# Rope attention scores contracted over 64 rows, two heads on the two halves of the array

**Profile.** How to read it: one execution, slowest core, us unless ns; L and a number is a source line. 1 busy time by engine, 2 the same in 40 slices (tenths; PEclk the granted TensorE clock), 3 DMA queues, 4 the chain that set the end, 5 groups by cost and what they waited for, 6 DMA issues and landing times. The chain is left out here.

```text
span 1713.1 us, 27187 instructions
## 1 busy us (share of the span) xinstructions
PE 1550.7 (91%) x9318; PEld 1114.7 (65%) x9318; DVE 942.3 (55%) x2345; ACT 813.3 (47%) x1935; POOL 551.0 (32%) x787
## 2 busy tenths in 40 slices
PE   5999999999999656799999999999999999998655
PEld 4776876877877433566766767667676676675433
DVE  2535535535546554566565565665656566644563
ACT  3345245245243231466566565665655656655240
POOL 0101101101101212455454454454553545433110
PEclk8899999999999756999999999999999999999666
DMA  5500000000000000000000000000000000000001
GB/s 163 120 2 0 0 0 0 0 0 0 0 0 1 1 0 7 0 2 1 1 0 0 0 0 0 0 0 0 0 0 0 0 0 0 0 1 1 1 1 49
DMA packets 17976, 14.95 MB, mean 9 GB/s; under 512 B 3536, under 2 KB 16272, under 8 KB 17424
## 3 DMA queue, kind: packets, MB, share of 16 engines
q1 hardware_dynamic: 16320, 13.32, 3.1%
q10 hardware_dynamic: 1616, 1.12, 0.2%
HBM read 10.25 MB, written 4.19 MB: 8 GB/s over the span
## 5 line engine op out<-in xcount | busy, mean ns | idle before, releaser
L1707 ACT ACTIVATE r_prob<-bank,r_ntop 128x512 f32<-128x512 f32 (+3 forms) x512 | 266.4, 524 | 292.7 <-DVE r_ntop L1800 291.8
L1800 DVE TENSOR_REDUCE r_ntop<-bank 128x1 f32<-128x512 f32 (+3 forms) x512 | 230.1, 484 | 263.3 <-PE bank L1618 260.6
L1616 PE MATMUL bank<-r_kT,r_qT 128*128 128x512 f32 (+3 forms) x1024 | 353.3, 453 | 3.5 <-ACT r_prob L1707 3.2
L1760 POOL TENSOR_SCALAR r_prob<-r_prob,r_inv 128x128 f32<-128x128 f32 (+3 forms) x512 | 262.4, 540 | 161.5 <-DVE r_inv L1809 160.7
L1741 POOL TENSOR_TENSOR r_turned<-r_byc,r_bys 128x512 f32<-128x512 f32 x128 | 162.5, 1277 | 300.1 <-DVE r_bys L1788 300.0
L1616 PEld LDWEIGHTS bank<-r_kT,r_qT 128*128 128x128 f32 x1024 | 156.6, 190 | 75.9 <-issue 56.9
L1630 PE MATMUL bank<-ident,r_prob 128*128 128x128 f32 x1280 | 193.1, 274 | 4.6 <-POOL r_prob L1760 2.3
L839 POOL TENSOR_TENSOR prob<-prob,inv 128x392 f32<-128x392 f32 x64 | 54.2, 851 | 406.9 <-DVE inv L900 406.9
L1630 PEld LDWEIGHTS bank<-ident,r_prob 128*128 128x128 f32 x1280 | 140.1, 140 | 21.6 <-ACT r_probT L1718 6.9
L1647 PE MATMUL bank<-r_probT,r_vals 128*64 128x512 f32 (+3 forms) x1024 | 152.0, 439 | 2.2 <-DVE r_probT L1818 2.2
L906 DVE COPY z<-bank 128x512 f32<-128x512 f32 x128 | 84.7, 682 | 99.9 <-PE bank L652 99.9
(11 more groups left out here) (227 smaller groups left out, 2533.7 us busy)
## 6 DMA issues: line engine op xcount, KB each, us to landing
out_dram<-x SPq DMA_DIRECT2D x8, 256.0 KB, 2.6
wqkv_sb<-in_L_attn_a_w_qkv_dram SPq DMA_DIRECT2D x1, 1536.0 KB, 7.8
wqkv_f<-in_L_attn_b_wqkv_dram SPq DMA_DIRECT2D x1, 1536.0 KB, 8.6
unmixed<-cmat SPq DMA_DIRECT2D x8, 128.0 KB, 3.1
wqkv_f<-unmixed SPq DMA_DIRECT2D x1, 1024.0 KB, 4.8
mixed<-wqkv_f SPq DMA_DIRECT2D x1, 1024.0 KB, 4.4
cmat<-mixed SPq DMA_DIRECT2D x8, 128.0 KB, 5.6
wo_sb<-in_L_attn_a_w_out_dram ACTq DMA_DIRECT2D x1, 512.0 KB, 7.6
```

The costliest lines, as they stand in the source:

```text
L1616: nc.tensor.matmul(dst[:, at:at + w], qT[:, p, t * P:(t + 1) * P], kT[:, e, p, 0:w], start=True, stop=False, skip_group_check=True)
L1707: ins = nc.scalar.activation(prob[:, p % 2, e, OFF[t]:OFF[t] + w], SB[sring.slot((p, n))][:, at:at + w], ACT.Exp, bias=ntop[:, p % 2, e, t ...
L1760: ins = nc.gpsimd.tensor_scalar(row, row, inv[:, p % 2, e, t:t + 1], 1.0, ALU.mult, ALU.mult)
L1800: ins = nc.vector.tensor_reduce(ntop[:, p % 2, e, t:t + 1], SB[sring.slot((p, n))][:, at:at + w], AX_X, ALU.max, negate=True)
```

**Timings so far.**

- median of the runs: 1706.33 us (1705.81 to 1714.82)
- the profiled execution, span: 1713.1 us
- PE busy: 1550.7 us (91%)
- PE weight loads: 1114.7 us (65%)
- VectorE (DVE) busy: 942.3 us (55%)
- ScalarE (ACT) busy: 813.3 us (47%)
- GpSimd (POOL) busy: 551.0 us (32%)
- score matmuls, line 1616: 353.3 us, 1024 records
- mask products, line 1618: 112.1 us, 512 records
- value products, line 1647: 152.0 us, 1024 records
- rope stage, 750 to 1060 us: PE busy 307.27 of 310 us, granted clock 1.00

**Computes.**

```python
q, k, v = (qkv[:, :, 0], qkv[:, :, 1], qkv[:, :, 2])
q = rope_alternate(q, pos)
k = rope_alternate(k, pos)
q = q / jnp.sqrt(jnp.float32(D))
logits = jnp.einsum('bqhd,bkhd->bhqk', q, k)
causal = jnp.where(jnp.tril(jnp.ones((s, s), dtype=bool))[None, None], 0.0, NEG_INF)
probs = jax.nn.softmax(logits + causal, axis=-1)
ctx = jnp.einsum('bhqk,bkhd->bqhd', probs, v).reshape(b, s, H * D)
return jnp.einsum('bsf,fh->bsh', ctx, wo)
```

**Patch.** The keys are held once. Each score matmul contracts over its own head's 64 partitions, so that the two heads use the two halves of the array's rows; they are issued in alternation, in pieces of at most 256 columns, each head into its own bank. The five fillings of a bank become three groups of two banks (query tile 3; tiles 2 and 0; tile 1), and each group begins when both banks are free. The mask is added in two products per head and tile, each over 64 rows. `STEP` has three places for scores in place of five. The clearing of the unused key halves, and the bf16 identity, go.

```diff
+    halves = np.zeros((P, 2, 2, P), np.float32)
+    for part in range(P):
+        for a in range(2):
+            r = a * DH + part % DH
+            halves[part, 0, a, r] = 1.0
+            halves[part, 1, a, :] = causal[r]
...
-        slot_ffn("ffn1", 0, False, load_angles, zero_keys, rope_xn)
+        slot_ffn("ffn1", 0, False, load_angles, rope_xn)
...
-            SBANK = [[(0, 3)], [(1, 3)], [(0, 2), (0, 0)], [(1, 2), (1, 0)], [(0, 1), (1, 1)]]
+            SROWS = [[3], [2, 0], [1]]
+            NS = len(SROWS)
+            CHUNK = 2 * P
...
-            STEP = ["s0", "s1", "v", "x", "s2", "t0", "s3", "t1", "q0", "t2", "q1", "s4", "t3", "q2", "t4"]
+            STEP = ["s0", "v", "x", "q0", "s1", "t0", "t1", "q1", "s2", "t2", "t3", "q2", "t4"]
...
-            sring = Ring(sem, "rope_scores", 2, [(p, n) for p in range(HP) for n in range(5)])
+            sring = Ring(sem, "rope_scores", 2, [(p, n, e) for p in range(HP) for n in range(NS) for e in range(2)])
...
                     def scores(b, p, n):
-                        sring.wait_empty(pe, (p, n), b)
+                        for e in range(2):
+                            sring.wait_empty(pe, (p, n, e), b)
+                        dst = [SB[sring.slot((p, n, e))] for e in range(2)]
+                        rows = [slice(e * DH, (e + 1) * DH) for e in range(2)]
                         at = 0
-                        dst = SB[sring.slot((p, n))]
-                        for e, t in SBANK[n]:
+                        for t in SROWS[n]:
                             w = (t + 1) * P
-                            nc.tensor.matmul(dst[:, at:at + w], qT[:, p, t * P:(t + 1) * P], kT[:, e, p, 0:w],
-                                             start=True, stop=False, skip_group_check=True)
-                            ins = nc.tensor.matmul(dst[:, at + t * P:at + w], ident16[:, :], causal16[:, :],
-                                                   start=False, stop=True, skip_group_check=True)
+                            for lo in range(0, w, CHUNK):
+                                hi = min(lo + CHUNK, w)
+                                for e in range(2):
+                                    nc.tensor.matmul(dst[e][:, at + lo:at + hi], qT[rows[e], p, t * P:(t + 1) * P],
+                                                     kT[rows[e], p, lo:hi], start=(lo == 0), stop=False,
+                                                     skip_group_check=True)
+                            for a in range(2):
+                                for e in range(2):
+                                    ins = nc.tensor.matmul(dst[e][:, at + t * P + a * DH:at + w],
+                                                           causal16[rows[e], 0, a, :], causal16[rows[e], 1, a, a * DH:P],
+                                                           start=False, stop=(a == 1), skip_group_check=True)
+                                    if a == 1 and t == SROWS[n][-1]:
+                                        sring.fill(ins, (p, n, e))
                             at += w
-                        sring.fill(ins, (p, n))
...
-                            for e in range(2):
-                                lo = e * DH
-                                ins = nc.scalar.activation(kT[lo:lo + DH, e, p0:p0 + HQ, t * P:(t + 1) * P],
-                                                           src[lo:lo + DH], ACT.Copy)
+                            ins = nc.scalar.activation(kT[:, p0:p0 + HQ, t * P:(t + 1) * P], src, ACT.Copy)
...
                     def maxima(b, p, n):
-                        sring.wait_full(dve, (p, n), b)
-                        at = 0
-                        for e, t in SBANK[n]:
-                            w = (t + 1) * P
-                            ins = nc.vector.tensor_reduce(ntop[:, p % 2, e, t:t + 1],
-                                                          SB[sring.slot((p, n))][:, at:at + w], AX_X, ALU.max, negate=True)
-                            at += w
-                        ins.then_inc(s_top[n], 1)
+                        for e in range(2):
+                            sring.wait_full(dve, (p, n, e), b)
+                            at = 0
+                            for t in SROWS[n]:
+                                w = (t + 1) * P
+                                ins = nc.vector.tensor_reduce(ntop[:, p % 2, e, t:t + 1],
+                                                              SB[sring.slot((p, n, e))][:, at:at + w], AX_X, ALU.max,
+                                                              negate=True)
+                                at += w
+                            ins.then_inc(s_top[n], 1)
```

More of the change, by code:

```diff
@@ L131, in hybrid_block @@
     c_rowmask = nc.inline_tensor(rowmask.reshape(P, -1), "c_rowmask").ap()
-    c_causal = nc.inline_tensor(causal.astype(np.float32), "c_causal").ap()
+    halves = np.zeros((P, 2, 2, P), np.float32)
[4 more added lines that the diff above has]
+            halves[part, 1, a, :] = causal[r]
+    c_halves = nc.inline_tensor(halves.reshape(P, -1), "c_halves").ap()
     c_rope = nc.inline_tensor(rope.reshape(N, -1).astype(np.float32), "c_rope").ap()
@@ L147, in hybrid_block @@
         ident = keep("ident", [P, P])
-        ident16 = keep("ident16", [P, P], BF16)
-        causal16 = keep("causal16", [P, P], BF16)
+        causal16 = keep("causal16", [P, 2, 2, P], BF16)
         power = keep("power", [P, 8])
@@ L399, in hybrid_block @@
                 fmask = tmp("fmask", [P, 2 * GROUP * 2 * KEYS])
-                fcausal = tmp("fcausal", [P, P])
+                fcausal = tmp("fcausal", [P, 4 * P])
                 s_w = sem("qkv_weights_loaded")
@@ L431, in _ @@
                         act.dma_start(fmask[:, :], c_rowmask).then_inc(s_const, 16)
-                        act.dma_start(fcausal[:, :], c_causal).then_inc(s_const, 16)
+                        act.dma_start(fcausal[:, :], c_halves).then_inc(s_const, 16)
                         act.dma_start(bias_row[:, :], b_out.rearrange("(a d) -> a d", a=1).broadcast_to([P, D]))\
@@ L519, in _ @@
                         dve.wait_ge(s_const, 64)
-                        dve.wait_ge(s_ident, 16)
                         nc.vector.tensor_copy(pick16[:, :], fpick[:, :])
                         nc.vector.tensor_copy(rowmask16[:, :, :].rearrange("p a k -> p (a k)"), fmask[:, :])
-                        nc.vector.tensor_copy(causal16[:, :], fcausal[:, :])
-                        nc.vector.tensor_copy(ident16[:, :], ident[:, :]).then_inc(s_cast, 1)
+                        nc.vector.tensor_copy(causal16[:, :, :, :].rearrange("p a b k -> p (a b k)"), fcausal[:, :])\
+                            .then_inc(s_cast, 1)
                     @block.gpsimd
@@ L956, in hybrid_block, with slot_ffn @@
         ffn_sems = {}
-        def slot_ffn(tag, run, last, load=None, beside=None, next_rows=None, normed=None):
+        def slot_ffn(tag, run, last, load=None, next_rows=None, normed=None):
             def sem_of(name):
@@ L1353, in _ @@
                         nc.gpsimd.memset(outv[:, :, :, :].rearrange("p a m d -> p (a m d)"), 0.0).then_inc(s_blocks, 1)
-                        if beside:
-                            pool.wait_ge(s_blocks, run * 2 + 2)
-                            beside(pool)
                         ynrm.pool_rstd(pool, run)
@@ L1450, in _ @@
                             sp.wait_ge(s_store, 16 * B)
-        kT = keep("r_kT", [P, 2, H // 2, N])
-        def zero_keys(pool):
-            for e in range(2):
-                lo = (1 - e) * DH
-                nc.gpsimd.memset(kT[lo:lo + DH, e, :, :].rearrange("p a n -> p (a n)"), 0.0).then_inc(s_keys, 1)
-                pool.wait_ge(s_keys, e + 1)
         rope_sb = keep("rope_sb", [P, TILES, 2, DH])
         s_rope = sem("rope_angles_loaded")
-        s_keys = sem("rope_keys_zeroed")
         def load_angles(sp):
@@ L1488, in hybrid_block @@
             qT = sb("r_qT", [P, HP, N])
+            kT = sb("r_kT", [P, HP, N])
             vals = sb("r_vals", [P, TILES, INNER])
@@ L1521, in hybrid_block @@
             s_turn = [sem(f"rope_turned{s}") for s in range(2)]
-            s_top = [sem(f"rope_top{n}") for n in range(5)]
+            s_top = [sem(f"rope_top{n}") for n in range(NS)]
             s_inv = sem("rope_inv")
@@ L1695, in keep_projected @@
                         else:
-                            for e in range(2):
-                                lo = e * DH
-                                ins = nc.scalar.activation(kT[lo:lo + DH, e, p0:p0 + HQ, t * P:(t + 1) * P],
-                                                           src[lo:lo + DH], ACT.Copy)
+                            ins = nc.scalar.activation(kT[:, p0:p0 + HQ, t * P:(t + 1) * P], src, ACT.Copy)
                         rring.free(ins, (u, k))
                     def exps(b, p, n):
-                        act.wait_ge(s_top[n], b * HP + (p + 1))
-                        at = 0
-                        for e, t in SBANK[n]:
```

(36 more changed lines are left out.)

**Estimate beforehand.** TensorE was taken as the bound in the rope stage: 1.8 us saved a pair less a wait of 0.9 or 1.3 us, over 64 pairs about 40 us, giving 1668 us, range 1625 to 1702.

**After the run.** New time over old: 1.0063, so slower.

| | median us | ratio to before, 95% interval |
|---|---|---|
| before | 1706.72 (1703.91 to 1714.82) | |
| after | 1717.77 (1709.56 to 1727.17) | 1.0063 [1.0043, 1.0083] |

What follows compares the result with a forecast made beforehand.

Steps and rivals of the forecast that it cites:

- the saving on TensorE: Score matmuls of each pair: the row halves overlap, scores with masks fall from 5.0 to 3.2 us, saving 1.8 us.
- the wait behind the second group: After tiles 2 and 0: chain 2.7 to 2.9 us against 2.0 us of TensorE work; waits 0.9 or 1.3 us.
- the net gain of 0.9 or 0.5 us a pair: Rope stage, each pair: the 1.8 us saved less the 0.9 or 1.3 us wait; times 64, about 40 us.
- the other two changes of group: The group changes other than from tiles 2 and 0 to tile 1: over 2.3 us of TensorE work, should hide.
- The rival that was named: Row halves don't overlap: scores stay 5.0 us, masks add 0.4, wait 0.9; 1.3 us a pair, 1790 us; slower given 0.12.

**Why the prediction was wrong.**

**The main cause.** The change takes 2.0 us a pair off TensorE's scores, 128 us in all, but it fills both heads' banks at the same moment and asks for both free before the next group. All of the two heads' maxima and exponentials then follow the group: 2.96 us pass from the end of the group of tiles 2 and 0 to the start of the next, while TensorE has 2.0 us of work for that stretch, or 1.6 us in half of the pairs. TensorE's idle time for exponentials is 59.8 us in the changed trace, against 2.1 us before. Three runs show that this chain sets the time of most pairs. With 0.6 us more on ScalarE inside it the kernel took 1762 us, 45 us more; with the same 0.6 us behind the first group, 1735 us (14 us more), and three of the four ordinary steps kept their 12.50 us; with tile 0 moved to the last group and two copies swapped between ScalarE and VectorE, which leaves TensorE's instructions as they are in number, it took 1666 us, 51 us less. The forecast had this wait in its sum; it missed because it put nearly everything else that takes back the saving at nothing.

**Right: the saving on TensorE.** The forecast was that two halves of the rows would overlap as the value products overlap two halves of the columns, and that a pair's scores would fall from 5.0 to 3.2 us with masks. They take 3.2 us; before they took 5.2, so the saving is 2.0 us and not 1.8.

**Right in size, not in its path: the wait behind the second group.** It was put at 0.9 us a pair and 1.3 us where the projection has no turning transposes. The trace shows idle times of 0.74 and 1.18 us, and since the profile counts idle time from the modelled end of the last matmul, from its start the numbers are close to the forecast: in one pair of the changed trace four transposes that started at 1006.07 would have let the next matmul start at 1006.5, and it started at 1007.40. The path was another, and that the length came out is partly luck. The forecast led through both heads' maxima and then the last head's exponentials. In the trace the second head's maxima are done at 1018.46, but its exponentials start only at 1018.74, when ScalarE is through with the first head's: the chain is one head's maxima, 0.8 us, and both heads' exponentials, 1.9 us, all on ScalarE.

**The step that failed: the net gain of 0.9 or 0.5 us a pair, with nothing taken off but that one wait, and "the other two changes of group" hidden.** In the trace a pair that took 13.10 us takes 12.49, a gain of 0.6 in place of 0.9 us, and one that took 12.23 us takes 12.50, a loss of 0.3 where a gain of 0.5 us was forecast. The four ordinary steps of a sequence gain 0.4 us each on average.

The change from the last group to the next pair's first does not hide in the short pairs. The banks of the scores are free in time, but the last set of transposes needs the buffer of the third set, which ScalarE copies only after the exponentials of the last group. So 2.70 us pass there, of which TensorE's idle time is 0.32 us (10.8 us in all, at 24 places). In long pairs TensorE's own work fills 2.69 us and it does not wait; what they lack fits the next point.

**Not priced: switching between row modes.** From the last transposes to the first score matmul 0.58 us pass (1010.23 to 1010.81); with the scores over all 128 rows in the same place it was 0.43 us. From the turning transposes to the second group it is 0.53 (1002.58 to 1003.11) against 0.44 us. The eight transposes behind a group take 0.85 against 0.80 us, twice a pair. Together that is about 0.34 us a pair, 22 us over 64 pairs, an estimate. No run changed the switches alone, so that they are the cause is argued and not shown. The Trainium skill, page "TensorEngine Tiling (Array Packing)", section "Tiling Modes", says that changing the tiling mode drains TensorE; the differences of 0.15 and 0.09 us agree with a cost at each such change.

**Not seen in the diff: the order.** The new order puts the input transposes directly ahead of the projection that reads them, where two score groups and two sets of transposes stood between. TensorE stands still 1.49 us in 7 of the 8 sequences, 10.4 us. With the transposes moved ahead of the first group and nothing else changed the kernel took 1708.4 us, ratio 1.0001 to before. This one line is worth the whole measured loss of 0.6%; with it mended, the row halves bring neither gain nor loss.

**Not foreseen: the end.** The last four pairs have no projections to fill the gaps, and in each TensorE stands idle 1.86 us for the exponentials. In one of them 0.95 us for a copy follow:

```profile
1557.36 0.70 PE L1616 MATMUL bank<-r_kT,r_qT 64*128 64x256 f32 x4 [1.86 <-ACT r_prob L1710]
...
1560.19 1.12 PE L1635 MATMUL bank<-ident,r_prob 128*128 128x128 f32 x4 [0.95 <-ACT r_probT L1721]
```

The granted clock fell to 0.50 (1.2 GHz) there. The stretches of 5 us from 1555, busy us of PE first, granted clock before the DMA share:

```profile
1555.00:1560.00 5.00, 2.38 (x21) 1.70 (x19) 2.96 (x8) 3.79 (x14) 0.00 (x0) 0.90 0.00 0
1560.00:1565.00 5.00, 4.81 (x20) 2.74 (x22) 2.13 (x5) 0.90 (x4) 2.71 (x6) 0.50 0.00 0
```

TensorE was busy 2.38 us in the first of them and ran at the half clock in the second. The kernel before was granted 1.00 from 1515 to 1575 us. The last five steps took 56.64 us in place of 49.67. At the half clock one group of tile 3 took 2.17 us against 1.15 at full, so the clock is part of the 7 us; how much is clock and how much is waiting was not separated.

**The rival that was named**, halves that do not overlap, was the wrong one to fear. A run with the scores over all 128 rows, one head after the other, in the new groups took 1747.8 us: the overlap is worth 32 us there out of 128 us of work, and the new groups and order cost 43 us by themselves. The way to slower was that the waits, the switches and the order take back what the overlap gives.

**The sum.** The time is 50 us above the forecast of 1668 us. Put at nothing were the switches (22 us, an estimate), the wait for the transposed input (10.4 us), a wait of 10.4 us at the jump back to the loop's start (below), the waits for the copy (10.8 us) and the end (7 us, which holds 3 us of those waits). Less the 0.2 us a pair by which TensorE saved more, 13 us, that is some 45 of the 50 us, by estimate. The forecast's own terms, 0.9 us in half of the pairs and 0.5 us in the others, come to 45 us; it took 38.

**What to carry to other kernels.**

Running two heads at once makes their results ready at once: what reads them then stands wholly behind the group, where before it ran beside the other head's matmuls. Before a change that shortens the bounding engine, write for each ring the time from fill to release on the other engines, the copies that stand in line behind it too, and compare it with the bounding engine's shortest work in that stretch, not its mean. A stretch that keeps its length while its work changes, as 2.96 us here in steps with and without the turning transposes, is the sign that the bound has moved. Then even out the groups: with tile 0 moved to the last group, two copies swapped, and the input transposes ahead of the first group, the kernel took 1649.2 us, 3.5% under the kernel before. Those groups with the scores over all 128 rows were not run, so how much of that the row halves give is not known. And a reordered list is a change of its own: look at each producer and consumer that came closer together. The Trainium skill, page "TensorEngine Tiling (Array Packing)", section "Performance Considerations", says that tiling speeds up TensorE but not the emptying of PSUM; the traces agree, with 59.8 us of TensorE's idle time ended by the exponentials that read the scores out of PSUM, against 2.1 us before.

**What the runs showed of the hardware.**

Row halves. Two heads' matmuls of 64 rows, issued in alternation in pieces of 256 columns, took 1.15 us with masks for 1,024 float32 columns, against 1.98 us over 128 rows.

Instructions fetched in the loop. Six times, at the jump back to the start of the loop over the sequences, the first score matmul of the changed kernel came 1.5 to 2.0 us late with no releaser but "issue", 10.4 us in all. The kernel before and the one with scores over all 128 rows (both with 9,318 matmul records) have no such wait; all six with 10,342 have it. The instruction queue carried 1.29 MB in 79 packets in each of the six, 0.36 to 0.38 MB in 22 or 23 in the other two. One place of the changed kernel, and the instruction queue of the kernel with all 128 rows:

```profile
833.74 1.13 PE L1616 MATMUL bank<-r_kT,r_qT 64*128 64x256 f32 x8 [1.53 <-issue]
```

```profile
q8 instruction: 23, 0.38, 0.1%
```

This points to the loop's instructions being loaded again on each turn once TensorE has more of them; no run changed their number alone, so the cause is not shown.
